# One strided sum of ten partials becomes a fold of four additions, in a cross-network kernel (DLRM tower)

**Trace summary.** How to read it: one execution, slowest core, us unless ns; L and a number is a source line. 1 busy time by engine, 2 the same in 40 slices (tenths; PEclk the granted TensorE clock), 3 DMA queues, 4 the chain that set the end, 5 groups by cost and what they waited for, 6 DMA issues and landing times.

```text
span 1590.4 us, 28467 instructions
## 1 busy us (share of the span) xinstructions
PE 1361.7 (86%) x6656; PEld 1064.6 (67%) x6656; DVE 1405.0 (88%) x2724; ACT 1079.5 (68%) x3477; POOL 1116.1 (70%) x852
## 2 busy tenths in 40 slices
PE   0588888988889888998889888898889988899897
PEld 0366666866677666876668666686667766688676
DVE  2279999799988999799997999979998899989993
ACT  1267777687757777577766777667776777758782
POOL 7687788567866688666875678766886668845551
PEclk9899999999999999999999999999999999999998
DMA  6123111031110311113110221103111031111000
GB/s 198 44 60 70 48 49 50 3 71 48 50 51 6 92 46 36 42 35 83 49 35 19 56 62 50 51 3 72 46 49 51 9 95 41 37 37 42 7 1 1
DMA packets 87988, 75.29 MB, mean 47 GB/s; under 512 B 52361, under 2 KB 58641, under 8 KB 87140
## 3 DMA queue, kind: packets, MB, share of 16 engines
q1 hardware_dynamic: 77050, 70.45, 16.1%
q0 software_dynamic: 10752, 2.77, 2.0%
HBM read 13.98 MB, written 2.24 MB: 10 GB/s over the span
## 4 chain that ended last, share of the span: by engine, by line
DVE 34%; issue 30%; PE 28%; POOL 4%; DVEq 2%; ACT 1%; DMA 0%; ACTq 0%; POOLq 0%
DVE parts L609 13%; PE y_act L770 9%; DVE x L620 7%; PE y_dve L770 6%; PE misc L788 5%; POOL emb L345 4%; DVE x_diag L626 4%; DVE z L552 2%; DVE x_now L570 2%; PE g_ps L778 2%; DVEq L82 2%; PE cin L749 2%; DVE z_lo L560 2%; PE misc L799 1%; DVE res L580 1%
## 5 line engine op out<-in xcount | busy, mean ns | idle before, releaser
L435 ACT ACTIVATE scaled<-y_act,x_now 128x128 f32<-128x128 f32 x2560 | 741.5, 392 | 339.0 <-PE y_act L770 315.0
L360 POOL TENSOR_TENSOR parts<-parts,scaled 128x512 f32<-128x512 f32 x384 | 524.9, 1367 | 83.2 <-ACT scaled L435 65.0
L609 DVE SCALAR_TENSOR_TENSOR parts<-y_dve,x_now,parts 128x128 f32<-128x128 f32 x1664 | 470.9, 337 | 70.7 <-PE y_dve L770 69.9
L345 POOL DMA_INDIRECT emb<-in_tbl,ids_tile x336 | 403.5, 1201 | 71.8 <-issue 40.2
L360 POOL TENSOR_TENSOR parts<-scaled 128x512 f32<-128x512 f32 x128 | 187.5, 1465 | 287.8 <-ACT scaled L435 275.4
L770 PE MATMUL y_act<-w_hi,x_hi 128*128 128x512 f32 x768 | 343.9, 448 | 21.8 <-issue 17.5
L620 DVE TENSOR_REDUCE x<-parts 128x128 f32<-128x1280 f32 x128 | 309.1, 2415 | 0.2 <-DVE parts L609 0.2
L770 PE MATMUL y_act<-w_lo,x_hi 128*128 128x512 f32 x768 | 306.9, 400 | 0.0
L770 PE MATMUL y_act<-w_hi,x_lo 128*128 128x512 f32 x768 | 306.5, 399 | 0.0
L770 PE MATMUL y_dve<-w_hi,x_hi 128*128 128x512 f32 (+1 forms) x512 | 217.9, 426 | 56.2 <-DVE parts L609 53.9
L770 PE MATMUL y_dve<-w_lo,x_hi 128*128 128x512 f32 (+1 forms) x512 | 197.1, 385 | 0.0
(11 more groups left out here) (88 smaller groups left out, 1549.2 us busy)
## 6 DMA issues: line engine op xcount, KB each, us to landing
x_shift<-x_f SPq DMA_DIRECT2D x620, 78.0 KB
x_same<-x_f SPq DMA_DIRECT2D x93, 78.0 KB
emb<-in_tbl,ids_tile POOLq DMA_INDIRECT x336
g_sb<-in_w_t SPq DMA_DIRECT2D x1, 2496.0 KB, 18.5
w<-in_w_t SPq DMA_DIRECT2D x1, 2496.0 KB, 24.3
turned<-emb SPq DMA_DIRECT2D x7, 312.0 KB, 5.9
x_f<-turned SPq DMA_DIRECT2D x7, 312.0 KB
x_f<-turned SPq DMA_DIRECT2D x7, 128.0 KB
```

The lines of the kernel that those rows point to most:

```text
L345: nc.gpsimd.indirect_dma_start(out=emb[:, f * D:(f + 1) * D], out_offset=None, in_=tables[f], in_offset=bass.IndirectOffsetOnAxis(ap=ids_t ...
L360: nc.gpsimd.tensor_tensor(out_, a, b, ALU.add).then_inc(s_pool, 1)
L435: ins = nc.scalar.activation(to[:, k * H:(k + 1) * H], y_act[(AC * i + m) % ACT_BANKS][:, k * H:(k + 1) * H], ACT.Copy, scale=x_now[:, i % ...
L609: ins = nc.vector.scalar_tensor_tensor(out=acc, in0=y, scalar=x, in1=b1_rows[:, :] if n == 0 else acc, op0=ALU.mult, op1=ALU.add)
```

**Old kernel.**

| | before |
|---|---|
| time, median of three runs | 1592.66 us (1588.19 to 1593.55) |
| span of the profiled execution | 1590.4 us |
| VectorE (DVE) busy | 1405.0 us, 88% |
| TensorE (PE) busy | 1361.7 us, 86% |
| GpSimd (POOL) busy | 1116.1 us, 70% |
| ScalarE (ACT) busy | 1079.5 us, 68% |
| sum of the ten partials (L620), 128 times | 309.1 us busy, 2415 ns each |

**Computes.**

```python
def _cin_layer(X0, Xi, W, b):            # B rows, 39 fields, D = 16, H = 128
    H = W.shape[0]
    F0_, Fi = (X0.shape[1], Xi.shape[1])
    Wr = W.reshape(H, F0_, Fi)
    return jnp.einsum('hjk,bjd,bkd->bhd', Wr, X0, Xi) + b[None, :, None]
X0 = embedded_features
Ws = [(W0, b0), (W1, b1), (W2, b2)]
Xi = X0
res = []
for W, b in Ws:
    Xi = _cin_layer(X0, Xi, W, b)
    res.append(Xi.sum(axis=2))
return jnp.concatenate(res, axis=1)
...
h = jnp.concatenate([z, dense_ctx], axis=1)
h = jnp.maximum(h @ W_top1 + b_top1, 0.0)
h = jnp.maximum(h @ W_top2 + b_top2, 0.0)
y = h @ W_top3
```

**Modification.** The one reduction, which reads the ten partials with a stride of 128 elements, becomes four contiguous additions on VectorE. The first adds the 4 direct partials to GpSimd's 4 (512 columns), the second adds the halves of that (256), the third adds VectorE's own 2 (256), and the fourth adds the remaining 2 into x2 (128). Each addition waits for the one before it through a new semaphore. The waits ahead of the sum stay as they were, and so does its place in the order of VectorE's instructions.

```diff
+FOLDS = 3
...
+        s_fold = sem("parts_folded")
...
                 wait(dve, s_pool, t, GPT * POOL_STEPS, POOL_STEPS * (i + 1))
                 wait(dve, s_steps, t, GPT * STEPS, STEPS * (i + 1))
                 wait(dve, s_g, t, GPT, i - 1)
-                nc.vector.tensor_reduce(x2[:, i % 2, :], parts[:, i % 2, :, :].rearrange("p s h -> p h s"), AX_X,
+                own, half = parts[:, i % 2, 0:2, :], OWN - JC // 2
+                total, direct = parts[:, i % 2, 2:OWN, :], parts[:, i % 2, OWN:PARTS, :]
+                low, high = parts[:, i % 2, 2:half, :], parts[:, i % 2, half:OWN, :]
+                nc.vector.tensor_tensor(total, total, direct, ALU.add).then_inc(s_fold, 1)
+                wait(dve, s_fold, t, GPT * FOLDS, FOLDS * i + 1)
+                nc.vector.tensor_tensor(low, low, high, ALU.add).then_inc(s_fold, 1)
+                wait(dve, s_fold, t, GPT * FOLDS, FOLDS * i + 2)
+                nc.vector.tensor_tensor(low, low, own, ALU.add).then_inc(s_fold, 1)
+                wait(dve, s_fold, t, GPT * FOLDS, FOLDS * i + 3)
+                nc.vector.tensor_tensor(x2[:, i % 2, :], parts[:, i % 2, 2, :], parts[:, i % 2, 3, :],
                                         ALU.add).then_inc(s_x2, 1)
```

**Predicted.** VectorE was taken to bound the kernel, busy 88% of the span. Holds turned the fold's undisturbed win of some 60 us into +46 us, mostly given back around it, leaving about +8 us: 1600 us, range 1552 to 1645 us.

**Effect.** Run time went up by 3.2%.

The kernel with the fold took 1645.58 us (median of four runs, 1640.19 to 1647.6), against 1593.11 us before: a ratio of 1.0315, with a 95% interval of 1.0279 to 1.035. It is 52.5 us slower.

A forecast was written before the change was run, and what follows sets the result against it.

The forecast's parts named there:

- VectorE bounds the kernel here, and the sum does not wait.: At the strided sum: VectorE busy 88% of the span, idle only 0.2 us in all before the sum's 128 instances.
- Undisturbed, the fold takes about 1.85 us and wins 0.5 us a group, some 60 us.: Four additions at 0.68, 0.41, 0.41 and 0.28 us, with waits about 1.85 us, replace about 2.33 us a group.
- An addition of VectorE waits out one of GpSimd that runs; the strided sum does not.: 896-column addition: 1.08 us undisturbed, 2.34 us beside GpSimd's addition; strided sum 2.35 us beside two, so four instructions become holdable.
- The fold is held 0.36 us a group more than it saves, 46 us in all.: Fold's place in ten sums: six win about 0.3 us each, one loses 0.3, three lose about 1.7; +0.36 us a group.
- The three-in-ten groups with a loss of 1.7 us: Three of ten sums at the start of a GpSimd pair: holds of 1.15 and 1.3 us, a loss of about 1.7.
- An earlier `z_lo` and the holds of GpSimd give most of that back; the likeliest is +8 us.: After the fold: earlier `z_low`, often missing GpSimd's start by 0.2 us, and GpSimd held in turn return most of 46 us.
- The rival: Fold falls into GpSimd's 2 to 3 us pause before its first addition; most of 60 us arrives, 1545 us; chance of faster 0.40.

**Why the direction was right and the size far too small.**

**The main cause.** VectorE bounds the kernel, and the additions of the fold share a port with GpSimd's additions: an addition or a copy of VectorE and an addition of GpSimd wait for each other, where the strided sum waited for none. The fold saves 74 us of VectorE's busy time undisturbed, but VectorE's holds grow by 126 us: 66 us in the fold itself, 51.5 us more in the 39-column copy of `x_now`, 40.5 us more in `z`, less 26.9 us in `z_lo` and 5.6 us in `x_diag` (`z` and `z_lo` are operations with two inputs on 896 columns, and `z_lo` stands right ahead of the copy). The difference is the 52 us lost. With GpSimd's additions cut to 16 columns the fold won by 34.1 us (1407.41 to 1373.27 us), and a strided sum about as long as the undisturbed fold, but off the port (it leaves out two of the ten partials), came 66.5 us below the kernel before (1520.56 us), where the fold stood 52.5 us above it (1645.58 us).

**"VectorE bounds the kernel here, and the sum does not wait."** Right. Its busy time and the span rose by the same amount, 52.6 and 52.4 us.

**"Undisturbed, the fold takes about 1.85 us and wins 0.5 us a group, some 60 us."** Right for one fold: 1.88 us from its start to the next instruction. In busy time it saves 74 us, of which 13 us are idle time between its additions, and some 60 us are left, as forecast. With GpSimd's additions cut to 16 columns, 34 us arrived: VectorE waited 28 us longer for TensorE's products (TensorE was 93% and 94% busy).

**"An addition of VectorE waits out one of GpSimd that runs; the strided sum does not."** Right. With the fold and GpSimd's additions cut, `z` fell to 1080 ns, `x_diag` to 484 ns and `x_now` to 184 ns, while the strided sum took 2435 ns with the additions cut and 2415 ns with them whole.

**"The fold is held 0.36 us a group more than it saves, 46 us in all."** Too dear. The three-in-ten groups with a loss of 1.7 us were taken from the phases of the kernel before, and these did not stay. The first addition's median was 735 ns against 677 at the least, and the fold came out 7.4 us shorter than the strided sum in busy time and some 6 us longer with the idle time between its additions.

**"An earlier `z_lo` and the holds of GpSimd give most of that back; the likeliest is +8 us."** This is the step that failed: the instructions around the fold gave nothing back but lost 59.5 us more (51.5 + 40.5 - 26.9 - 5.6). `z_lo` did get earlier and did give back 26.9 us. But where GpSimd's addition has to wait behind `z_lo`, it and the next instruction of VectorE want the port at the same moment. That instruction is the copy of `x_now`, which the sum left out altogether. Such waits rose from 57 groups to 78, and the copy came second in 68 of them where it had been in 21, at 1.1 us a time. That gives +51.5 us on the copy. It also gives most of the +40.5 us on `z`, not named either: behind a held copy `z` took 2062 ns, behind a free one 1509 ns, which makes some 38 us over 68 groups.

Written as a sum over an axis of length one, which is not held, the copy gave back 53.5 us (from 52.5 us above the kernel before to 1.0 us below it, 1586.04 us); put ahead of `z_lo`, 50.8 us (to 1592.09 us). Without the fold, the unheld form gave 28.0 us. So about 25.5 us (53.5 - 28.0) of the 52.5 us are holds of the copy, with what hangs on them, that came with the fold, and about 27 us remain with the copy unheld. Each kernel is taken here against the kernel before on its own chip, and the two parts carry an error of a few us.

The forecast was +8 us, and the time measured, 1645.6 us, lies 0.6 us past the upper end of the range of 1552 to 1645 us (as a ratio on the 1592.66 us that the forecast started from, 1.0315, it is 1642.8 us). That the direction was met is partly luck: +8 us was the rest of two larger terms, +46 us for the fold and some -38 us for what surrounds it, and in busy time they measured -7.4 us and +59.5 us, both with the other sign. The rival, in which the fold falls into GpSimd's pause, was right about the first addition in 80 of 128 groups (at most 800 ns); it missed that the win is then paid by what follows.

**What stays open.** What decides whether the copy or GpSimd's waiting addition goes first when `z_lo` ends is not shown. The copy lost 21 of 57 such meetings before, 25 of 54 with the short strided sum and 68 of 78 with the fold. That it goes by the use of the port, and not by the length of the sum, rests on the short strided sum; the phases in between were not followed from group to group.

**What to carry to other kernels.**

When a form that does not contend is exchanged for a faster one that does, cost it by the holds on all instructions of both engines, not by its own duration: here the changed lines got 7 us shorter in busy time and the kernel 52 us longer. Compare the shortest, the median and the longest time of each line; where the median of a small copy is close to that of the other engine's instruction (1266 and 1337 ns here), the copy is held by it. Look first at the short instruction right behind a long one that holds the port: a form that does not need the port, or another place, cost a line or two here and was worth 51 to 54 us.

**What was not expected of the hardware.**

A copy of 39 float32 columns from SBUF to SBUF was held for a whole addition of GpSimd (169 ns at the least, 1266 ns in the median), but a `tensor_reduce` over an axis of length one does the same in 183 ns on average and was never held beside the fold: 178 to 190 ns in 128 instances.

```profile
L572 DVE TENSOR_REDUCE x_now<-x_bd x128: 178/184/190, 83.2 to 1529.4; 128x39 f32<-128x39 f32 x128
```

The strided sum costs (2415 - 1979) / 256 = 1.70 ns a column with a stride of 128 elements, from its forms with 1280 and 1024 columns. Removing holds at one place raised them at another: with the copy unheld or moved, the fold's pieces went from 301.7 to 372.2 and 371.4 us, and the kernel was still 51 to 54 us faster.
